# Feed-forward of two batches in every second attention step

**Profiler page.** One profiled execution on the slowest core, in us unless ns is written; L12 is line 12 of the kernel. 1 busy time (PEld: TensorE's weight loads), 2 busy tenths in 40 slices (PEclk: granted clock), 3 DMA queues, 4 the chain that ended last, 5 costly groups with the idle time before them and its releaser, 6 DMA issues. The chain is left out here.

```text
span 557.5 us, 9257 instructions
## 1 busy us (share of the span) xinstructions
PE 500.8 (90%) x3120; PEld 394.0 (71%) x3120; DVE 382.4 (69%) x810; ACT 243.6 (44%) x509; POOL 171.3 (31%) x137
## 2 busy tenths in 40 slices
PE   5895999999999999999999789999998179898884
PEld 2474787877878778788787678878776068787762
DVE  1676587797776957768669876656643357788656
ACT  0350143351342333424323056643462087999941
POOL 0654089994330323303335005012221670000000
PEclk9996899999999999999999798999999569999988
DMA  8475014115150150311400008000000120000000
GB/s 281 197 235 188 9 38 151 38 38 188 38 186 2 38 188 19 128 78 38 150 0 0 1 0 304 10 20 19 20 22 27 39 58 11 2 11 11 19 11 29
DMA packets 14714, 39.64 MB, mean 71 GB/s; under 512 B 2837, under 2 KB 6425, under 8 KB 14176
## 3 DMA queue, kind: packets, MB, share of 16 engines
q1 hardware_dynamic: 13280, 36.99, 19.2%
q0 software_dynamic: 1408, 2.33, 1.5%
HBM read 37.97 MB, written 2.23 MB: 72 GB/s over the span
## 5 line engine op out<-in xcount | busy, mean ns | idle before, releaser
L584 ACT COPY x_sb<-bank 128x256 f32<-128x256 f32 x64 | 23.8, 372 | 143.0 <-PE bank L1253 127.5
L881 DVE TENSOR_TENSOR gT<-bank,decay 128x512 f32<-128x512 f32 x64 | 44.2, 691 | 57.0 <-PE bank L1263 56.8
L1238 PE MATMUL bank<-x_sb,gT 128*128 128x64 f32 x512 | 72.4, 287 | 10.4 <-DVE gT L881 10.4
L861 DVE TENSOR_TENSOR_SCAN decay<-dec_b,con 128x1024 f32<-128x1024 f32 x32 | 76.4, 2448 | 3.3 <-DMA dec_b<-dec_scratch 3.1
L1238 PEld LDWEIGHTS bank<-x_sb,gT 128*128 128x128 f32 x512 | 64.4, 197 | 17.7 <-issue 10.3
L579 ACT COPY bcT<-bank 128x512 f32<-128x512 f32 x64 | 37.5, 588 | 59.9 <-PE bank L1227 59.9
L872 DVE TENSOR_TENSOR y_all<-ysum,sz 128x256 f32 (+1 forms) x64 | 52.1, 814 | 7.3
L1291 PE MATMUL bank<-woutT,tr 128*128 128x256 f32 x256 | 56.8, 380 | 0.0
L1251 PE MATMUL bank<-wxz_hi,h0hi 128*128 128x512 f32 x128 | 56.6, 442 | 0.0
L1291 PEld LDWEIGHTS bank<-woutT,tr 128*128 128x128 f32 x256 | 48.1, 191 | 7.0 <-issue 0.9
L1253 PE MATMUL bank<-wxz_hi,h0lo 128*128 128x512 f32 x128 | 51.9, 406 | 0.0
(11 more groups left out here) (218 smaller groups left out, 967.6 us busy)
## 6 DMA issues: line engine op xcount, KB each, us to landing
dec_b<-dec_scratch SPq DMA_DIRECT2D x32, 512.0 KB, 5.8
wbc<-in_wbc SPq DMA_DIRECT2D x8, 512.0 KB, 5.6
wxz<-in_wxz SPq DMA_DIRECT2D x8, 512.0 KB, 3.5
woutT<-in_woutT SPq DMA_DIRECT2D x1, 2048.0 KB, 11.3
d_row<-in_d_row SPq DMA_DIRECT2D x1, 1024.0 KB, 13.0
x_tok<-in_x SPq DMA_DIRECT2D x8, 128.0 KB, 2.2
kv_new<-in_w SPq DMA_DIRECT2D x1, 1024.0 KB, 7.5
w_in<-in_w SPq DMA_DIRECT2D x1, 1024.0 KB, 10.6
```

Of the source, the lines that this page charges most:

```text
L861: nc.vector.tensor_tensor_scan(decay[:, h, :], dec_b[:, h, :], eye, 0.0, ALU.mult, ALU.add).then_inc(s_scan, 1)
L881: nc.vector.tensor_tensor(gT[:, s, :, :].rearrange("s (i e) t -> s e i t", e=2), bank[:, 2 + 2 * s:4 + 2 * s, 0:256].rearrange("s e (i t) ...
L1238: last = nc.tensor.matmul(bank[:, 6 + s, h * HP:(h + 1) * HP], gT[:, s, h, :], x_sb[:, s, h * HP:(h + 1) * HP], start=True, stop=True)
```

**Timings so far.**

- median of three runs: 558.85 us (554.97 to 563.92)
- the profiled execution: 559.59 us, its span 557.5 us
- TensorE matmul, busy: 500.8 us, 90%
- VectorE, busy: 382.4 us, 69%
- ScalarE, busy: 243.6 us, 44%
- GpSimd, busy: 171.3 us, 31%
- mean granted TensorE clock: 0.954
- eight Gelu activations, 128x1024: 8.9 us, 1,114 ns each
- twelve table loads in the attention steps: 6 before Gelu, 6 before Exp, 1,283 ns each

**Reference program.**

```python
x = x + attn_block(cond(x, ...))                      # the mixer, not touched here
x = x + ffn(cond2(x, Wq, Wk, Wv, Wo, ...), w1, w2)    # attention, then feed-forward

def bitlinear(x, w):
    scale = 127 / max(|x|) over the row               # one per token
    return round(x * scale) / scale @ quantised(w).T

def ffn(x, w1, w2):                                   # 256 -> 1024 -> 256
    return bitlinear(gelu(bitlinear(x, w1)), w2)
```

**Change tried.** The hidden layer and Gelu of two batches are done in every odd step (batches n-3 and n-2), the rounded transposes and second matmul of two batches in every even step, and the final additions in every odd step. The first batch of a pair has its hidden matmul and Gelu between the third and the fourth group of probabilities, the second batch after the fourth. Both batches use banks 3 and 4, so the second hidden matmul waits for the first Gelu; both use bank 6 for the rounded transposes, so the second set waits for the copy of the first. The second matmul of odd batches writes to bank 6 instead of bank 0.

```diff
 # ScalarE
+            def activated(m):
+                act.wait_ge(s_h, m + 1)
+                if m >= 2:
+                    act.wait_ge(s_gq, 2 * m - 2)
+                nc.scalar.activation(hid[:, m % 2, :], bank[:, 3:5, :].rearrange("p a n -> p (a n)"),
+                                     ACT.Gelu, scale=back[:, 0, m:m + 1]).then_inc(s_gelu, 1)
...
                 if n < B:
-                    probabilities_out(n, 2, 4)
-                if 0 <= n - 2 < B:
-                    if n >= 4:
-                        act.wait_ge(s_gq, 2 * n - 6)
-                    act.wait_ge(s_h, n - 1)
-                    nc.scalar.activation(hid[:, s, :], ..., ACT.Gelu, ...)
+                    probabilities_out(n, 2, 3)
+                if n % 2 and 0 <= n - 3 < B:
+                    activated(n - 3)
+                if n < B:
+                    probabilities_out(n, 3, 4)
+                if n % 2 and 0 <= n - 2 < B:
+                    activated(n - 2)
                 if n + 1 < B:
                     exps(n + 1)
 # VectorE
-                if 0 <= n - 4 < B:
-                    m = n - 4
+                for m in range(max(n - 5, 0), min(n - 3, B)) if n % 2 else ():
                     dve.wait_ge(s_f, m + 1)
...
-                if 0 <= n - 3 < B:
-                    m, t = n - 3, 1 - s
+                for m in () if n % 2 else range(max(n - 4, 0), min(n - 2, B)):
                     dve.wait_ge(s_gt, m + 1)
...
-                if 0 <= n - 2 < B:
-                    dve.wait_ge(s_gelu, n - 1)
...
+                for m in range(max(n - 3, 0), min(n - 1, B)) if n % 2 else ():
+                    dve.wait_ge(s_gelu, m + 1)
...
+                    quantised(hid[:, m % 2, :], gq[:, m % 2, :], gr, 1, m, s_gq)
 # TensorE
-            def hidden(m):
+            def hidden(n, m):
                 pe.wait_ge(s_xte, m + 1)
-                pe.wait_ge(s_max, 8 * min(m + 4, B))
+                pe.wait_ge(s_max, 8 * min(n + 2, B))
+                if m:
+                    pe.wait_ge(s_gelu, m)
...
-            def rounded(m):
+            def rounded(n, m):
                 pe.wait_ge(s_gq, 2 * m + 2)
-                pe.wait_ge(s_pte, 4 * min(m + 4, B))
+                pe.wait_ge(s_pte, 4 * min(n + 1, B))
+                if m:
+                    pe.wait_ge(s_gte, m)
...
-            def ffn_output(m):
+            def ffn_output(n, m):
-                pe.wait_ge(s_gte, m + 1)
...
+                pe.wait_ge(s_gte, n - 2 if n - 2 <= B else B)
...
-                    last = nc.tensor.matmul(bank[:, 0, 0:DM], gqT[...], w2q[:, c, :], ...)
+                    last = nc.tensor.matmul(bank[:, 6 * (m % 2), 0:DM], gqT[...], w2q[:, c, :], ...)
...
                 if n < B:
-                    probabilities(n, 2, 4)
-                if 0 <= n - 2 < B:
-                    hidden(n - 2)
-                if 0 <= n - 3 < B:
-                    rounded(n - 3)
+                    probabilities(n, 2, 3)
+                if n % 2 and 0 <= n - 3 < B:
+                    hidden(n, n - 3)
+                if n < B:
+                    probabilities(n, 3, 4)
+                if n % 2 and 0 <= n - 2 < B:
+                    hidden(n, n - 2)
+                for m in () if n % 2 else range(max(n - 4, 0), min(n - 2, B)):
+                    rounded(n, m)
                 if n < B:
                     weighted(n)
-                if 0 <= n - 3 < B:
-                    ffn_output(n - 3)
+                for m in () if n % 2 else range(max(n - 4, 0), min(n - 2, B)):
+                    ffn_output(n, m)
```

More of the change, by code:

```diff
@@ L729, in _ @@
                 if n < B:
-                    probabilities_out(n, 2, 4)
-                if 0 <= n - 2 < B:
-                    if n >= 4:
-                        act.wait_ge(s_gq, 2 * n - 6)
-                    act.wait_ge(s_h, n - 1)
-                    nc.scalar.activation(hid[:, s, :], bank[:, 3:5, :].rearrange("p a n -> p (a n)"),
-                                         ACT.Gelu, scale=back[:, 0, n - 2:n - 1]).then_inc(s_gelu, 1)
+                    probabilities_out(n, 2, 3)
[5 more added lines that the diff above has]
+                    activated(n - 2)
                 if n + 1 < B:
@@ L1150, in _ @@
                                                 ALU.mult).then_inc(s_o, 1)
-                if 0 <= n - 4 < B:
-                    m = n - 4
+                for m in range(max(n - 5, 0), min(n - 3, B)) if n % 2 else ():
                     dve.wait_ge(s_f, m + 1)
                     if m >= 2:
-                        dve.wait_ge(s_out[s], 16 * (m // 2))
-                    nc.vector.scalar_tensor_tensor(o_out[:, s, :], bank[:, 0, 0:DM], back[:, 1, m:m + 1], x1[:, m, :],
+                        dve.wait_ge(s_out[m % 2], 16 * (m // 2))
+                    nc.vector.scalar_tensor_tensor(o_out[:, m % 2, :], bank[:, 6 * (m % 2), 0:DM], back[:, 1, m:m + 1], x1[:, m, :],
                                                    ALU.mult, ALU.add).then_inc(s_fin, 1)
@@ L1171, in _ @@
                         dve.wait_ge(s_f, m - 1)
-                    nc.vector.tensor_copy(gqT[:, t, :], bank[:, 6, :].bitcast(BF16)).then_inc(s_gte, 1)
-                if 0 <= n - 2 < B:
-                    dve.wait_ge(s_gelu, n - 1)
[L1175 to L1179, removed]
+                    nc.vector.tensor_copy(gqT[:, m % 2, :], bank[:, 6, :].bitcast(BF16)).then_inc(s_gte, 1)
+                for m in range(max(n - 3, 0), min(n - 1, B)) if n % 2 else ():
+                    dve.wait_ge(s_gelu, m + 1)
+                    if m >= 2:
+                        dve.wait_ge(s_gt, m - 1)
+                    if m:
+                        dve.wait_ge(s_gq, 2 * m)
+                    quantised(hid[:, m % 2, :], gq[:, m % 2, :], gr, 1, m, s_gq)
         @block.tensor
@@ L1374, in scores @@
                                 pe.wait_ge(s_max, 8 * n - 8 + 2 * g + 2)
-                                if n >= 4 and g == 2:
-                                    pe.wait_ge(s_gelu, n - 3)
+                                if n >= 5 and g == 2:
+                                    pe.wait_ge(s_gelu, n - 3 if n % 2 else n - 4)
                             rows = slice(g * HD, (g + 1) * HD)
@@ L1387, in attended @@
                 pe.wait_ge(s_klo, min(n + 3, B) if n + 2 < B else B)
-                if n >= 3:
-                    pe.wait_ge(s_fin, n - 2)
+                if n >= 4:
+                    pe.wait_ge(s_fin, n - 3 if n % 2 else n - 2)
                 for k in range(KD):
@@ L1418, in probabilities @@
                         pe.wait_ge(s_pte, 4 * n + q - 1)
-                        if q == 1 and n >= 4:
-                            pe.wait_ge(s_gte, n - 3)
+                        if q == 1 and n >= 5:
+                            pe.wait_ge(s_fin, n - 3 if n % 2 else n - 4)
                     for c in range(4 * q, 4 * q + 4):
@@ L1468, in weighted @@
                 last.then_inc(s_pv, 1)
-            def ffn_output(m):
-                pe.wait_ge(s_gte, m + 1)
-                pe.wait_ge(s_klo, min(m + 6, B))
-                pe.wait_ge(s_ote, min(m + 3, B))
+            def ffn_output(n, m):
+                pe.wait_ge(s_gte, n - 2 if n - 2 <= B else B)
+                pe.wait_ge(s_klo, min(n + 3, B))
+                pe.wait_ge(s_ote, min(n, B))
                 for c in range(FFT):
-                    last = nc.tensor.matmul(bank[:, 0, 0:DM], gqT[:, m % 2, c * P:(c + 1) * P], w2q[:, c, :],
+                    last = nc.tensor.matmul(bank[:, 6 * (m % 2), 0:DM], gqT[:, m % 2, c * P:(c + 1) * P], w2q[:, c, :],
                                             start=c == 0, stop=c == FFT - 1)
```

**Forecast.** ScalarE was taken as fullest, 11.19 of 11.8 us a step, with TensorE and VectorE close behind. Added waits of 7 us over two pairs plus 7 in the tail gave +14, so 572 us, 561 to 579; slower by over 2%: 0.58.

**After the run.** Change in run time: +2.8%.

The changed kernel takes 574.73 us (median of four runs, 572.48 to 577.31), the kernel before 560.97 us beside it (554.97 to 563.92). The ratio is 1.0284, with a 95% interval of 1.0174 to 1.0393. In a second comparison on one chip it was 1.0354 (1.0289 to 1.042). Ratios leave slow runs out and the medians beside them do not, so a ratio can differ a little from their quotient. The change makes the kernel slower.

The account below looks back on a forecast made before the run.

Parts of the forecast that it names:

- The loads give next to nothing: Attention steps: six of twelve 1.28 us table loads go, 7.7 us of ScalarE's work; a gain only if ScalarE alone set the pace.
- The hidden matmuls that share banks: Odd steps: the second hidden matmul waits for the first Gelu to empty its banks; TensorE stands 1.9 us.
- Two quantisations ahead of the heads: Each two steps: VectorE quantises two hidden tensors, 3.1 us each, before scaling the heads TensorE waits for; put at 2 us.
- The second set of rounded transposes: Even steps: these transposes wait for a copy behind VectorE's queue, 1.5 us.
- The pairs and the lead: Each two steps 3.5 us longer, 7 over two such pairs; before them, step 2 without Gelu gives back what doubled step 3 takes.
- The tail: Last loaded Gelu to the end: both last batches' quantisations, copies and output matmuls in a row, 30 us against 23.4, 7 more.
- The other side: Lighter even steps hide TensorE's and VectorE's waits, only ScalarE's 7.7 us count, end 3 us longer: about 554 us; no separate chance.

**Why the prediction was right, and where a size was off.**

The forecast was 572 us (561 to 579), slower, and 574.73 were measured. It was added up as 14 us more. The medians differ by 13.8, but the attention stage by itself grew by 17.4 us in the traces, and in a second comparison the changed kernel was 18 us slower by the medians and 20 by the ratio of 1.0354. So the way and the mechanism were right, the sum was 3 us short or more, and that the first medians agree so well is luck.

- **The loads give next to nothing.** The forecast was that ScalarE, though the fullest engine, has others close behind it, so that six loads of 1.28 us fewer don't come back. This holds in the main. In the kernel before with Identity in place of Gelu, which needs none of its four loads in a pair of steps, the first pair became 2.88 us shorter for 5.13 us of loads, and TensorE was busy for 20.61 of 20.61 us. With Gelu the pairing made this pair 4.3 us longer, and with Identity in both kernels, where no load could be saved, 4.8. So only 0.5 us of the 2.57 saved in a pair reached the time (an estimated 1.4, had the clock not fallen in that pair). Here the Trainium skill, *ScalarE: Activation LUTs* (section *What ACT_TABLE_LOAD costs*), puts a switch at about 1.28 us of load and 1.38 of drain. The load is 1,283 ns here too, but the switch in full is 1.3 us: a Gelu ended at 511.49, the load ran from 511.51, and the first exponential started at 512.80. The measured number decides.
- **The hidden matmuls that share banks.** TensorE was to stand 1.9 us until the first Gelu of a pair had emptied them. It stood 1.64, 1.69 and 1.89 us in the three pairs with loads.
- **Two quantisations ahead of the heads.** TensorE waits for the heads that VectorE scales only after both. The forecast was 2 us a pair; it was 1.68 and 1.71. With 1.00 us of VectorE's work there taken away (the maximum over 64 of 1024 columns), the wait was 0.68 and the pair 1.81 us shorter.
- **The second set of rounded transposes.** It waits for a copy behind VectorE's queue: 1.5 us forecast, 0.82 + 0.87 = 1.7 measured.
- **The pairs and the lead.** 3.5 us more a pair was forecast, 7 in all; it was 4.3 and 3.8, 8.1 in all. TensorE's waits grew by 3.5 and 3.4 us, as forecast, and what is over goes with a clock of 0.94 in place of 1.00, which no term stood for. In the lead (up to the Gelu of batch 1) the missing Gelu of step 2 was to give back what the doubled step 3 takes; it was 0.6 shorter.
- **The tail is the step whose size was off.** From the Gelu of batch 5 to the end it was put at 7 us more, 30 against 23.4. It was 9.9 more, 33.4 against 23.4 (and 35.9 in a second trace). The mechanism was right, that both batches stand in a row at the end: with batches 6 and 7 one per step again and all else paired, the tail took 26.2 us, at a clock of 0.87. What the sum lacked was TensorE's clock. The tail's mean granted clock fell from 0.84 to 0.74, and the two groups of 16 output matmuls took 3.47 and 3.60 us against 1.91 each at full clock, 3.2 us more. With TensorE kept busy by matmuls that nobody reads, the clock was 1.00 and the tail 28.7 us, which is 4.7 less and a little below the 30 forecast.
- **The other side**, that the lighter even steps hide the waits, did not come about: TensorE stands for 5.1 us of the first pair, and with the tail these waits outweigh every load that was saved.

The main cause of the slowdown is that the pairing puts the feed-forward of two batches in a row, behind shared PSUM banks and one VectorE queue, where one batch at a time had run beside attention. TensorE waits 5.1 us in the first pair of steps where it waited 1.6, and 5.9 in the second where it waited 2.5, which with the clock behind it makes the two pairs 8.1 us longer; and the last two batches have nothing left to run beside, which makes the tail 9.9 longer. Less the 0.6 of the lead these are the 17.4 us by which the attention stage grew in the traces. Up to 6 us of it are the lower clock: 4.7 in the tail, measured in one trace against full clock (the kernel before had 0.84 there itself), and some 1.4 in the pairs. The rest is the waits and the work in a row.

**What to carry to other kernels.**

Removing work from the fullest engine gains only down to the next engine: here TensorE had 10.7 of 11.8 us a step, so loads worth 5.1 us brought about 3. Batching two items to save a switch is paid for where the two share a buffer or a queue, and in the tail, where there is nothing to overlap with; price the end of a pipeline by itself. The middle can lose as well: with the last two batches one per step again, the kernel was still 9.7 us slower than the one before. When a change adds waits to TensorE, price the matmuls behind them at the lower clock too.

**What the runs showed of the hardware.**

TensorE's clock moved between its two levels behind short waits. In the changed kernel it waited 1.64 us for the shared banks and then 1.68 us for VectorE (1.71 in the next pair), and the transposes behind the second wait ran at half rate: eight in 1.91 us (1.56 to 1.92 over four traces with this order), against 1.04 at full clock. The granted clock was 0.50 there and 0.94 over the whole pair. Neither wait alone was followed by the fall. When the wait for VectorE was 0.68 us and the other 1.64, the same eight took 1.04 and the clock of the pair was 1.00. So it was with Identity in place of Gelu, where the wait for the banks was 0.86 and that for VectorE still 1.67, and in the kernel before, where a wait of 1.67 us stood ahead of eight transposes that took 1.04. But the waits do not tell everything: in the second pair of the changed kernel with Identity the clock stayed at 1.00 behind a wait of 1.71 us and fell to 0.50 only behind two later ones of 0.77 and 0.90, and 16 output matmuls then took 3.62 us. What makes it fall is not settled by these runs. The Trainium skill, *TensorE: Matmul & The Clock Gate* (Part 1), says that the array's clock is gated to 1.2 or 2.4 GHz by how busy the engine has been. On the two levels the trace agrees: a granted clock of 0.50 with eight transposes in 1.91 us, and of 1.00 with the same in 1.04.

The same program varies with the clock: the tail of the changed kernel took 33.37 us at 0.74 in one trace and 35.93 at 0.59 in another, while its first pair took 27.76 and 27.77. And useless matmuls can pay: 48 of them made the tail 4.7 us shorter than in the first of these traces, though over the whole kernel, at a ratio of 1.0279 to the kernel before, the gain can't be told from nothing.
